# Metaformer block, one core: the residual sum moved from the fused attention loop into the depthwise stage

**Profiler page.** One profiled execution on the slowest core, in us unless ns is written; L12 is line 12 of the kernel. 1 busy time (PEld: TensorE's weight loads), 2 busy tenths in 40 slices (PEclk: granted clock), 3 DMA queues, 4 the chain that ended last, 5 costly groups with the idle time before them and its releaser, 6 DMA issues.

```text
span 1857.5 us, 38214 instructions
## 1 busy us (share of the span) xinstructions
PE 1457.2 (78%) x10164; PEld 1162.8 (63%) x10165; DVE 1132.9 (61%) x2469; ACT 784.7 (42%) x1988; POOL 600.9 (32%) x500
## 2 busy tenths in 40 slices
PE   0593988968999999999998603999999999982222
PEld 0493988854666666666666502888888888861111
DVE  6895333324678877787876435666666666653443
ACT  0592444433456555565555323333333333322221
POOL 0000111112215645555555430444444444440000
PEclk9996878877889898888887556999999999995555
DMA  8424434446647675767562273222322223216776
GB/s 293 113 72 172 167 148 186 181 155 143 144 108 182 156 173 138 178 154 172 138 164 71 70 215 87 87 88 90 89 89 85 91 91 91 78 52 172 184 180 150
DMA packets 327462, 250.74 MB, mean 135 GB/s; under 512 B 219529, under 2 KB 305118, under 8 KB 326708
## 3 DMA queue, kind: packets, MB, share of 16 engines
q1 hardware_dynamic: 306687, 207.59, 41.9%
q0 software_dynamic: 20736, 42.69, 6.9%
HBM read 152.07 MB, written 105.57 MB: 139 GB/s over the span
## 4 chain that ended last, share of the span: by engine, by line
PE 64%; DVE 12%; DMA 11%; issue 5%; ACT 4%; SPq 2%; DVEq 1%; POOL 1%; ACTq 0%; POOLq 0%
PE ps L715 13%; PE ps L700 12%; DMA aux<-y_d 5%; PE ps L553 5%; PE ps L535 4%; PE ps L501 4%; PE ps L572 3%; PE ps L580 3%; PE ps L608 2%; PE ps L563 2%; ACT pool_ L1289 2%; PE ps L684 2%; PE ps L604 2%; PE ps L565 2%; PE ps L592 2%
## 5 line engine op out<-in xcount | busy, mean ns | idle before, releaser
L1543 POOL DMA_INDIRECT y_d<-pool_,to_s x176 | 252.3, 1434 | 326.3 <-DVE pool_ L1189 286.8
L1518 POOL DMA_INDIRECT rows_d<-aux,idx_s x192 | 201.9, 1052 | 185.9 <-DVE idx_s L1052 123.2
L715 PE MATMUL ps<-pool_,aux 128*128 x2112 | 248.5, 274 | 6.0 <-DVE aux L1181 3.2
L700 PE MATMUL ps<-aux,pool_ 128*128 128x256 f16 x2112 | 246.3, 273 | 0.7 <-issue 0.6
L715 PEld LDWEIGHTS ps<-pool_,aux 128*128 128x128 f16 x2112 | 199.6, 98 | 49.4 <-issue 24.9
L700 PEld LDWEIGHTS ps<-aux,pool_ 128*128 x2112 | 205.6, 98 | 25.9 <-issue 1.3
L1450 ACT ACTIVATE aux<-ps,b_s 128x256 f32<-128x256 f32 x352 | 138.0, 474 | 161.9 <-DVE aux L1181 159.9
L743 PE MATMUL ps<-ident_s,aux 108*128 108x108 f32 x192 | 42.9, 397 | 141.4 <-DVE aux L1222 141.4
L1189 DVE SCALAR_TENSOR_TENSOR pool_<-ps,pool_ 128x512 f32<-128x512 f32 x88 | 60.8, 691 | 142.3 <-PE ps L715 142.3
L1496 POOL COPY aux<-big 128x324 f32 x64 | 29.2, 457 | 360.5 <-PE ps L501 186.4
L553 PE MATMUL ps<-pool_,se_w_s 81*81 81x512 f32 x256 | 139.3, 671 | 5.3 <-DMA pool_<-k_d 5.3
(11 more groups left out here) (205 smaller groups left out, 3124.7 us busy)
## 6 DMA issues: line engine op xcount, KB each, us to landing
pool_<-rows_d SPq DMA_DIRECT2D x88, 258.0 KB
aux<-y_d SPq DMA_DIRECT2D x32, 648.0 KB
big<-in_x SPq DMA_DIRECT2D x2, 5184.0 KB, 20.9
xn_d<-big SPq DMA_DIRECT2D x16, 648.0 KB, 3.0
v_d<-aux SPq DMA_DIRECT2D x64, 162.0 KB, 1.9
ks_d<-aux SPq DMA_DIRECT2D x64, 162.0 KB, 2.0
pool_<-xn_d SPq DMA_DIRECT2D x32, 324.0 KB
pool_<-k_d SPq DMA_DIRECT2D x32, 324.0 KB
```

The costliest lines, as they stand in the source:

```text
L700: last = nc.tensor.matmul(o, w_s[:, a, bass.ds(e * (4 * PIECE) + (k * HID + j * 128), 128)], xh_s[:, par, b, k * SLOTS:(k + 1) * SLOTS], s ...
L715: last = nc.tensor.matmul(ps[:, 6 + par, s * C:(s + 1) * C], hh_s[:, par, a, j, s * 128:(s + 1) * 128], w_s[:, b, bass.ds(e * (4 * PIECE) ...
L1518: nc.gpsimd.indirect_dma_start(out=rows_d[:, :], out_offset=bass.IndirectOffsetOnAxis(ap=idx_s[0:Q, slot, k:k + 1], axis=0), in_=xf_s[0:Q, ...
L1543: nc.gpsimd.indirect_dma_start(out=y_d[:, :], out_offset=bass.IndirectOffsetOnAxis(ap=to_s[:, par, k:k + 1], axis=0), in_=yo_s[:, par, k, ...
```

**Old kernel.**

| | us |
|---|---|
| median of 3 runs | 1860.13 (1850.31 to 1865.62) |
| profiled execution | 1859.36, span 1857.5 |
| depthwise stage, 180 to 403 us | 223 |
| fused loop and its drain, 403 to 1060 us | 657 |
| weights, tables, first tile, 1060 to 1145 us | 85 |
| busy in the span: PE, DVE, ACT, POOL | 1457.2, 1132.9, 784.7, 600.9 |

**Computes.**

```
x1 = x + alpha * out1 + (1 - alpha) * out2           # x: 128 images, 256 channels, 9 x 9 pixels
xn   = layernorm over channels (x)
k1   = 9-tap convolution along the channels of xn, per pixel
v,ks = two depthwise 3 x 3 convolutions of xn        # ks with batch norm and relu
a    = softmax over 9 taps of a small two-layer product of (xn, k1)
k2   = softmax over the 81 pixels of a grouped product of (ks, xn)
out1 = sum over 9 taps of a * v (a band along the channels) + k1
out2 = ks + k2 * xn
y  = x1 + mixture_of_8_experts(layernorm(x1))        # top 2 of 8, tokens are pixels
```

**Patch.** The sum x + alpha k1 + (1 - alpha) ks is no longer formed in the fused loop. In the depthwise stage VectorE forms it per quad with two operations of 128x324 (with_keys, and two quads later with_spatial) in a new buffer res_s, into which x is loaded in parts of four quads, and SyncE's queue stores it as r_d. k1 of the lower half of the channels lies where the tap tables now are, so it is loaded back (load_low); that of the upper half is still in SBUF. ScalarE's eviction of ks now also waits until with_spatial has read the buffer's last content.

In the fused loop rc (of r_d) is loaded in place of kr (of k1_d) and xr (of x): three image tensors a group for four. GpSimd's two operations a group go, and of VectorE's five in without_band the addition of ks goes. GpSimd waits after each three of a pair's twelve scatters until they have landed. ScalarE and VectorE wait on the scatters' own semaphores and no longer on sent. TensorE's two small products of places run half a turn later: behind the band of the first half of the next turn, where before they stood behind tap_logits in the second half.

```diff
@@ sync: depthwise stage @@
+            part = DEPTH * QUAD * HW
+            def load_inputs(i, par):
+                sp.dma_start(res_s[:, par].rearrange("b k n -> b (k n)"),
+                             x[:, bass.ds(i * part, part)]).then_inc(S[f"xr_in{par}"], 16)
...
+            def load_low(q, slot):
+                sp.dma_start(low_s[:, slot], k1_d[:, bass.ds(q * (QUAD * HW), QUAD * HW)]).then_inc(S[f"low_in{slot}"], 16)
...
+            def store_rest(i, par):
+                sp.wait_ge(S["rq_c"], (i + 1) * DEPTH + 2 * CREDIT)
+                sp.dma_start(r_d[:, bass.ds(i * part, part)],
+                             res_s[:, par].rearrange("b k n -> b (k n)")).then_inc(S[f"st_r{par}"], 16)
...
                 for k in range(DEPTH):
...
+                    if k < low:
+                        sp.wait_ge(S["mk_c"], q + CREDIT)
+                        sp.sem_inc(S["settle_s"], 1)
+                        load_low(q + DEPTH - 1, (k + DEPTH - 1) % DEPTH)
+                    if k == 1 and not first:
+                        store_rest(i - 1, 1 - par)
+                    if k == DEPTH - 1 and not first and ahead:
+                        sp.wait_ge(S[f"st_r{1 - par}"], 16 * come + CREDIT)
+                        sp.sem_inc(S["settle_s"], 1)
+                        load_inputs(i + 1, 1 - par)
...
@@ sync: fused loop @@
-                for dst, src, come in ((kc_s, ks_d, "c_in"), (xc_s, xn_d, "c_in"), (kr_s, k1_d, "rk_in"),
-                                       (xr_s, x, "rk_in")):
+                for dst, src, come in ((kc_s, ks_d, "c_in"), (xc_s, xn_d, "c_in"), (rc_s, r_d, "rk_in")):
@@ tensor: pe_half @@
                 if valid(g - 4):
                     band(g - 4, h, i - 2)
+                if not h and valid(2 * i - 8):
+                    places(i - 4, min(2 * i - 4, GROUPS) if isinstance(i, int) else 2 * i - 4)
...
                 if valid(g):
                     tap_logits(g, h)
-                if h and valid(2 * i - 6):
-                    places(i - 3, 2 * i - 2)
@@ vector: depthwise stage, each quad behind its copy @@
+            def with_keys(q, par, slot, come, low, lows):
...
+                nc.vector.scalar_tensor_tensor(res_s[:, par, slot], k1, alpha_s[:, 0:1], res_s[:, par, slot],
+                                               ALU.mult, ALU.add).then_inc(S["mk_c"], 1)
+
+            def with_spatial(q, par, slot):
+                dve.wait_ge(S["ks_c"], q + 1 + CREDIT)
+                dve.wait_ge(S["mk_c"], q + 1 + CREDIT)
+                nc.vector.scalar_tensor_tensor(res_s[:, par, slot], ks_s[:, slot].rearrange("b c n -> b (c n)"),
+                                               alpha_s[:, 1:2], res_s[:, par, slot],
+                                               ALU.mult, ALU.add).then_inc(S["rq_c"], 1)
...
+                    with_keys(q, k // DEPTH, k % DEPTH, i + 1, low, i * 2 + (k // DEPTH + 1))
+                    if k >= 2 or not first:
+                        with_spatial(q - 2, (k - 2) % (2 * DEPTH) // DEPTH, (k - 2) % DEPTH)
@@ vector: without_band @@
-                link(nc.vector.tensor_tensor(e3, e3, xc_s[:, par].rearrange("p h b n -> p (h b) n"), ALU.mult))
+                link(nc.vector.scalar_tensor_tensor(e3, e3, alpha_s[:, 1:2], xc_s[:, par].rearrange("p h b n -> p (h b) n"),
+                                                    ALU.mult, ALU.mult))
...
-                link(nc.vector.tensor_tensor(e3, e3, kc_s[:, par].rearrange("p h b n -> p (h b) n"), ALU.add))
-                dve.wait_ge(S["r1_c"], g + 1)
-                nc.vector.scalar_tensor_tensor(x1_rows(g), e_s[:, par].rearrange("p h b n -> p h (b n)"),
-                                               alpha_s[:, 1:2], kr_s[:, par].rearrange("p h b n -> p h (b n)"),
-                                               ALU.mult, ALU.add).then_inc(S["t_c"], 1)
+                dve.wait_ge(S[f"rk_in{par}"], 32 * (p + 1))
+                nc.vector.tensor_tensor(x1_rows(g), e_s[:, par].rearrange("p h b n -> p h (b n)"),
+                                        rc_s[:, par].rearrange("p h b n -> p h (b n)"), ALU.add).then_inc(S["t_c"], 1)
...
@@ scalar: depthwise stage @@
                     act.wait_ge(S[f"st_v{par}"], 32 * (i * (CHUNK // QUAD // DEPTH) + k // DEPTH) + CREDIT)
+                    act.wait_ge(S["rq_c"], q - DEPTH + 1 + 2 * CREDIT)
@@ scalar: rows; vector: positions, likewise @@
-                act.wait_ge(S[f"sent{slot}"], before + CREDIT)
+                if not isinstance(before, int) or before > 0:
+                    act.wait_ge(S[f"scat{slot}"], 16 * 2 * DOUBLE * before)
@@ gpsimd: fused loop @@
-            def residual(g, par, i):
-                pool.wait_ge(S[f"rk_in{par}"], 64 * (i + 1))
-                settle()
-                nc.gpsimd.tensor_scalar(kr_s[:, par], kr_s[:, par], alpha_s[:, 0:1], None, ALU.mult).then_inc(S["ch_g"], 1)
-                pool.wait_ge(S["ch_g"], g + 1)
-                settle()
-                nc.gpsimd.tensor_tensor(kr_s[:, par], kr_s[:, par], xr_s[:, par], ALU.add).then_inc(S["r1_c"], 1)
...
             def scatter(p, slot, sent):
 
-                if sent is not None:
-                    pool.wait_ge(S[f"scat{1 - slot}"], 16 * 2 * DOUBLE * sent)
-                    pool.sem_inc(S[f"sent{1 - slot}"], 1)
                 pool.wait_ge(S["xft_c"], 2 * p + 2 + CREDIT)
                 pool.wait_ge(S["idx_c"], p + 1)
-                settle()
                 for k in range(2 * DOUBLE):
+                    if k % SUBS == 0:
+                        if k:
+                            pool.wait_ge(S[f"scat{slot}"], 16 * 2 * DOUBLE * sent + 16 * k)
+                        settle()
                     nc.gpsimd.indirect_dma_start(
...
```

More of the change, by code:

```diff
@@ L25 @@
 CHUNK = 32
-AUX = 4640
+AUX = 8528
+AUX_SHARED = 4640
 TAP_ROWS = 64 + 11
@@ L33 @@
 EARLY = 8
-PER_TURN = 43
+PER_TURN = 41
 REGION = BS * HW + SLOTS
@@ L46 @@
 CREDITED = """k1_c k1_ev tr_c xt_c xb_c v_c ks_c pt_c e_c x1_c fin_c gel_c cv_p mb_p tq_p st_v0 st_v1
-              st_v2 st_v3 lg_p raw_p msk_c t_c band_p w2_p xft_c lgr_c sent0 sent1 yo_c
-              back_p tag_c idx2_c""".split()
+              st_v2 st_v3 lg_p raw_p msk_c t_c band_p w2_p xft_c lgr_c yo_c
+              back_p tag_c idx2_c mk_c rq_c rq_c st_r0 st_r1""".split()
 def metaformer_kernel(nc, x, taps, tap_bn, tap_rows, toeplitz_mask, ident, band_masks, rot_masks, zstrings,
@@ L74, in dram @@
             return nc.dram_tensor(name, shape, fp32, kind="Internal").ap()
-        xn_d, k1_d, v_d, ks_d = (dram(n, [BS, C * HW]) for n in ("xn_d", "k1_d", "v_d", "ks_d"))
+        xn_d, k1_d, v_d, ks_d, r_d = (dram(n, [BS, C * HW]) for n in ("xn_d", "k1_d", "v_d", "ks_d", "r_d"))
         rows_d = dram("rows_d", [EXPERTS * REGION + SLOTS, WIDE])
@@ L136, in take_aux @@
             aux_at[0] += words
-            assert aux_at[0] <= AUX
+            assert aux_at[0] <= (AUX if aux_at[0] - words >= AUX_SHARED else AUX_SHARED)
             a = a if dt == fp32 else a.bitcast(dt)
@@ L172, in metaformer_kernel @@
         ks_s = take_aux(128, DEPTH, QUAD, HW)
+        aux_at[0] = AUX_SHARED
+        res_s = take_aux(128, 2, DEPTH, QUAD * HW)
+        low_s = take_aux(128, DEPTH, QUAD * HW)
         cursor[0] = 0
         kq_s = take(HW, 2, 2, G, C)
-        xc_s, vc_s, kc_s, xr_s, kr_s = (take(128, 2, HALVES, G, HW) for _ in range(5))
+        xc_s, vc_s, kc_s, rc_s = (take(128, 2, HALVES, G, HW) for _ in range(4))
         a_s = take(HW + 1, 2, G, C)
@@ L188, in metaformer_kernel @@
         sm_s = take(128, 2, 4, HALVES * G)
+        cursor[0] += 2 * HALVES * TOK
         attention_end = cursor[0]
@@ L252, in metaformer_kernel @@
                    k1_out0 k1_outm k1_out1 u_in0 u_in1 xp_c xb_c tr_c xt_c k1_c k1_ev tab_in mask_in tab_c xq_c rk_in0
-                   rk_in1 mb_p mb_e0 mb_e1 tq_p pt_c cv_p v_c ks_c r1_c st_v0 st_v1 st_v2 st_v3 ch_d ch_g kq_in0
+                   rk_in1 mb_p mb_e0 mb_e1 tq_p pt_c cv_p v_c ks_c st_v0 st_v1 st_v2 st_v3 ch_d kq_in0
                    kq_in1 c_in0 c_in1 v_in0 v_in1 t_c se1_p a_c lg_p lgs_c ex_c ar_c arx_c raw_p msk_c sa1_p a2_c
                    l2_p l2m_c e_c band_p x1_c phase_a wst_in0 wst_in1 wst_in2 whi_c wlo_c b2_in rm_p rw_c mean_c
-                   t1_p lgr_c sq_c ln_c rstd_c nmr_c probs_c ex2_c tot_c tri_p xft_c idx_c sent0 sent1
+                   t1_p lgr_c sq_c ln_c rstd_c nmr_c probs_c ex2_c tot_c tri_p xft_c idx_c
                    scat0 scat1 ends_c base_c pad_out tab_r rin0 rin1 tt_p xhi_c xlo_c h_p gel_c hhi_c
                    hlo_c w2_p yo_c tag_c idx2_c yst0 yst1 gat0 gat1 mx0_c mix_c back_p fin_c out_s meta_c settle_s xk_c
-                   settle_a""".split()
+                   settle_a
+                   xr_in0 xr_in1 low_in0 low_in1 low_in2 low_in3 mk_c rq_c st_r0 st_r1""".split()
         S = {n: sem(n) for n in names}
@@ L300, in _ @@
             sp.wait_ge(S["win_out"], 16)
+            part = DEPTH * QUAD * HW
+            def load_inputs(i, par):
```

(84 more changed lines are left out.)

**Effect.** Run time went up by 5.1%.

The changed kernel takes 1949.56 us (median of 10 runs, 1937.33 to 1965.64) against 1858.37 us for the kernel before (10 runs): 5.1% slower, ratio 1.0507 with a 95% interval of 1.0461 to 1.0553. The prediction said 1874 us, 1845 to 1902. The profiled execution took 1940.67 us, with a span of 1938.8 us.

The account below looks back on a forecast made before the run. The prediction took TensorE to set the fused loop's pace. Its terms, +20 (depthwise stage) +3 (last store of r) +9 (drain) -13 (places) -5 (load waits), sum to +14, so 1874 us, range 1845 to 1902.

Parts of the forecast that it names:

- the depthwise stage would lose 20 us: Depthwise stage: added transfers overfill the queue, stores of v and ks come late, ScalarE and TensorE follow; 20 us lost.
- two more VectorE operations a quad just fit: Depthwise stage: two added 128x324 operations, estimated at 0.5 us each, fit VectorE's 1.30 us idle in a 1.99 us quad.
- The 3 us for the last store of r ahead of the loop: Between depthwise stage and fused loop: the last store of r adds 3 us.
- the loop gains 18 us: Fused loop: the gain forecast as two terms, 13 us from moving places and 5 us from vanished load waits.
- 13 by the clock behind the short products of places: Fused loop: with places moved, TensorE's key products shorten, 0.8 us a turn, 13 us in 16 turns.
- 5 by load waits: Fused loop: waits for loads vanish, saving 5 us.
- the scatter in threes cost something in the drain alone, 9 us: Drain: scatters in threes wait three more times for a landing of about 1.7 us, some of it twice; 9 us lost.
- TensorE sets the pace in the loop: Fused loop: TensorE is busy throughout at clock 0.86, so relieving GpSimd, VectorE and loads mostly frees engines not waited for.

**Why the prediction was wrong.**

The main cause of the 91 us: in the depthwise stage the load of x comes too late, seven times by about 8 us. The buffer for x and r (the residual sum) holds two parts of four quads. x of the next part can be loaded only when r of the part before has been formed, stored and landed, and the load stands in SyncE's order behind the stores of a fourth quad. VectorE wants x 1.8 to 3.9 us before SyncE issues it, and a load then takes 5.0 us (median) to land. VectorE waited 57.4 us for these loads, TensorE stood 46.9 us behind VectorE's copies, and came back at the lower level of its clock (0.71 of full speed over the stage, 0.80 before). The stage took 311.8 us against 230.3. With the same bytes and operations in pieces of two quads, each loaded and stored earlier, it took 252.5 us; without reloading x at all, 248.7 us. Half of the 14 loads are late and not all of them, because the other half fall into the tap builds between the chunks.

A second fault hid a gain that would have paid for part of this: the scatters in threes, in the fused loop. The changed kernel stands at 1.0507 of the kernel before, with the pieces alone at 1.0269, with twelve scatters at once alone at 1.0276, and with both at 1.0016. So by the times the two edits give back alike, some 2.3% each: of the 59 us that the pieces save the stage, about 44 reach the time (0.0238 of 1860 us, an estimate), as in the traces the loop in threes ran longer behind the shorter stage.

Point by point:

- That the depthwise stage would lose 20 us because the queue carries too many bytes, so that stores of v and ks come late and hold up ScalarE and TensorE, was the step that failed, in size and in mechanism. The stage lost 81.5 us, and ScalarE waited for no store in it. With x loaded in time and k1 of the lower channels not loaded back, it moved 252 GB/s at a DMA share of 0.73 in 231.9 us, 1.6 us more than before. These bytes fit; what counts is when a transfer may be issued, and who stands still until it lands. I had added up the volume and not followed one buffer round: formed, stored, landed, loaded, landed. The lower k1, loaded three quads ahead, costs about 20 us, by the run that left its reload out; whether an earlier issue would save them was not tried.
- That two more VectorE operations a quad just fit was right. They take 0.54 us each and start 0.46 us apart, VectorE is busy for 147 us in the stage and not 86, and with the loads out of the way the stage is 1.6 us longer in all.
- The 3 us for the last store of r ahead of the loop were about right as a wait: SyncE's queue waited 2.6 us for it to land. What that cost TensorE was not taken apart.
- That the loop gains 18 us, 13 by the clock behind the short products of places and 5 by load waits, met the 17.4 us of the trace by luck. Places was right in its mechanism: moved alone, it shortened the loop from 577.8 to 558.7 us in one execution each, though the time by only 8 us (ratio 0.9965). But the sum hid two larger terms. With the twelve scatters issued at once the loop took 540.1 us, every late turn 34.3 us in place of 37.5, at a granted clock of 0.95 in place of 0.86 with TensorE busy throughout in both. So there was a gain of 38 us, of which 19 come from the rest of the change (GpSimd's operations, its signal that released the slots, the fourth load, places together with these; not taken apart).
- The prediction had the scatter in threes cost something in the drain alone, 9 us. There, with the weights' load, the changed kernel lost 1.6 us, and twelve at once made that stretch 3.5 us shorter. The cost lies in the loop: a scatter of 30 us in turns of 34 us makes the rows of a later pair wait, 32.8 us of ScalarE in the stretch from 700 to 1000 us, and then TensorE. In the traces the loop lost 20 us by it in the changed kernel (560.4 against 540.1) and 34 us with pieces of two quads (590.7 against 556.8). Of the 20, about 10 are idle time of TensorE and 10 a longer busy time for the same products; of the 34 with the pieces, 7 and 27, at a granted clock of 0.83 against 0.87. Why the clock falls further there is open. The changed kernel without the threes took 1916.3 us.
- That TensorE sets the pace in the loop, so that relief of the others mostly frees engines that were not waited for, was too quick. A TensorE that is busy all the time at 0.86 of its clock still has room. Of the 38 us that the loop gained with twelve at once, 30 are TensorE's own busy time for the same products (562.4 to 532.1 us), and only part of that is places.

On reading such a row the Trainium skill, Perfetto Trace Analysis, section Identifying the Most-Contended Engine, says that TensorE's busy share is not a good measure of how near it is to its limit. This case agrees, by way of the granted clock (0.86 and 0.95): TensorE was busy for 225.3 of 225.3 us before and, with twelve scatters at once, for 206.0 of 206.0 us, with the same number of products.

On the wait between threes the Trainium skill, DMA: Bandwidth & Descriptors, section Anatomy of one DMA — SWDGE (gpsimd) path, gives about 2 us that a transfer needs beside moving its data, most of it until the last byte is confirmed. The trace has more, with the moving of the data in it: 2.5 us of GpSimd's idle time in the drain, after the third issue has ended, and up to 6.0 us beside the image loads.

With both faults mended (pieces of two quads, twelve scatters at once) the kernel takes 1858.66 us, a ratio of 1.0016 (0.9977 to 1.0055): in its trace the 21 us that the loop gains pay for the 21 us that the depthwise stage still loses, most of them to the lower k1. With 4.6 MB of that reload left out it is 1835.23 us, a ratio of 0.989.

What stays open: the last stage, whose code the change does not touch, took 202.1 us in the profile of before and 213.9 in that of after. It took 216.6 us in the kernel with places alone, which adds neither a buffer nor a transfer, and 208.8 to 213.5 in the others, so I take the 11.8 us for the spread of single executions; no run isolates it. How the 19 us of the loop beyond places divide among the parts of the change was not tried either. Nor is it shown why the loop in threes, unchanged in code, took 560.4 us in one kernel and 590.7 and 593.2 us in the two with a shorter depthwise stage; what the traces show is TensorE's granted clock, 0.89 and twice 0.83.

**What to carry to other kernels.**

When a buffer is filled, used, stored and filled again by one queue, follow one round of it in the trace: the moment at which the engine wants the next content against the moment at which the queue may issue its load. Bytes per second say nothing on that; halving the piece added no bytes and no memory here and gave 59 of the 81.5 us back that the stage had lost. A throttle put between transfers (here in threes) has to be priced against the whole turn, with everything else that is then in flight, and against who waits for the last of them. And where a busy engine's clock is below full, look at what short work stands ahead of the long: moving two small products shortened the loop by 19 us in the trace, and the time by 8.

**What the runs showed of the hardware.**

- Without an idle gap, TensorE's granted clock fell within a run of short products (16 of 9 columns, then 4 of 8): the transposes behind them took 1.09 us against 0.63 for four. With the 4 of 8 columns moved elsewhere the same half turn stayed at full speed, though not in every turn.
- The same 2768 products of the fused loop kept TensorE busy for 542.5 us at a granted clock of 0.89 and for 575.7 us at 0.83, with the loop's code unchanged.
- VectorE's two 128x324 operations from SBUF to SBUF, 0.54 and 0.55 us long, started 0.46 us apart, so together they took less than their durations add up to.
- 252 GB/s at a DMA share of 0.73, in transfers of 162 to 648 KB, left the depthwise stage within 1.6 us of its length at 162 GB/s and 0.44, while one load of 648 KB issued 2.9 us after it was wanted cost 9.8 us.
